# Decoder kernel: norms that subtract the mean itself, and Fourier weight products over the nonzero blocks

## The chip, the cores and the metric

The kernel runs on the eight cores of one Trainium2 chip. Every core does the same program on an eighth of the rows, and no core waits for another. The metric is the device time of the slowest core in microseconds; the profile is one such execution.

## What is computed

Two decoder layers on `x` of 64 x 64 x 256, in 32 bits, six steps in all: attention of 16 heads with a distance bias, attention of one wide head over context and new keys, a quantised feed-forward with gelu, attention by Fourier products, quantised cross attention of 16 heads, and eight experts of which each row uses two, with a shared one. Each step's result is added to `x` and normed, without weights:

```python
def _layernorm(x, axis=-1, eps=1e-05):
    m = jnp.mean(x, axis=axis, keepdims=True)
    v = jnp.var(x, axis=axis, keepdims=True)
    return (x - m) / jnp.sqrt(v + eps)
```

In the Fourier attention `q = x @ W_q.T` and `kv = x @ W_kv.T` are cut into 16 heads of 16 values, and each head's 16 values are transformed (`jnp.fft.fft`), normed, summed along the sequence, multiplied and transformed back.

## The kernel before

A core has 512 rows, in four tiles of 128 (`NT`). Each of six stages (ALIBI, WIDE, FFN, FOURIER, CROSS, EXPERTS) does its steps for tile 0 to 3, and the stages of different tiles overlap: while tile 0 is in WIDE, tile 2 is still in ALIBI. The order is not left to chance: the table `DUE` gives each step of each engine, for each tile, a due time, and `schedule` sorts an engine's steps by it. An engine then issues its list in that order, and each step waits on semaphores counted up by the steps it needs. A step that waits holds up everything behind it on its engine. SP issues nearly all DMAs by a list of the same kind.

A norm has these steps. VectorE: "stats" (L327), "moments" (L330, mean and variance into `mv`), "minus_mean" (L333, the mean times -1 into `minus`). GpSimd: "rstd" (L345 adds eps, L347 raises to the power -0.5) and "apply" (L355: the row plus `minus`, times `rs`), which waits for two semaphores, `negated` of L333 and `rstd` of L347, and releases the next stage of that tile. There are six norms for four tiles, so 24 of each.

"prepare fourier" 0 and 1 (L581) make the weights that take `x` straight to the transformed q and kv: `f_wq` or `f_wkv`, by halves of 128 rows (`f`) and 128 columns (`c`), times the transform matrix `dft`, whose 256 columns stand in 16 groups of 16 heads (column 16 j + h). Each of the two is four matmuls of 256 columns, two summed in PSUM for each `c`. They stand in TensorE's list at 18.9 and 23.7; "fourier" 2 and 3 (L587) make the weights of the way back.

Around them stand, on TensorE, ALIBI's "qk" (L802, projections of q and k), "scores" (L760), "values" (L843), "probs" (L815, transposes of probabilities) and "weighed" (L859, probabilities by values; moving operand `k.vb[:, p, bt, :, n, :]`, two runs of 17 columns); on VectorE the masked keys (L970) and the largest values of the FFN's weights (L522); on ScalarE the queries (L898) and the copy of the turned probabilities (L906). "split" cuts the experts' weights into two 16-bit parts: ScalarE's "high" makes both `w_hi` (L656) and the scaled copy (L657), GpSimd's "low" the difference (L662), and SP loads the next piece when "low" has freed a buffer. "gate_up" (L1621) is the experts' first product, six matmuls for each unit.

Of the kernel before, what the change touches and what calls it, by code (L numbers as in the profile page):

```python
# [18 lines left out]
P = 128  # L19
# [53 lines left out]
def landed(u, n=1):  # L73
# [85 lines left out]
        ("split", "high"): (11.3, 16.9, 22.7, 30.4, 32.6, 33.9, 37.6, 38.8, 41.4, 44.6, 52.6, 57.5, 58.9, 60.7,  # L159
            67.8, 68.7, 69.6, 78.3, 79.6, 82, 92.2, 93.8, 101.3, 102.2, 113.7, 117.6, 123.9, 124.7, 144.2,  # L160
            145.9, 150.1, 154.8),
    },
    "vector": {
        (ALIBI, "keys"): (7.7, 13.7, 23.5, 34.8),
# [4 lines left out]
        (ALIBI, "projected"): (32.1, 44.8, 50.1, 59.5),  # L169
        (ALIBI, "stats"): (32.5, 45.2, 50.6, 59.9),  # L170
        (ALIBI, "moments"): (33.5, 46.2, 51, 60.7),
        (ALIBI, "minus_mean"): (34.7, 47.9, 51.2, 61.4),
        (WIDE, "keys"): (44.3, 52.8, 58.9, 69.3),
        (WIDE, "max"): (47.5, 54.2, 61.6, 71.2),
        (WIDE, "minus_max"): (47.8, 54.5, 61.9, 72.6),
# [2 lines left out]
        (WIDE, "sum"): (56.6, 62.2, 68.5, 78.5),  # L178
        (WIDE, "stats"): (57.7, 62.7, 69, 79),
        (WIDE, "moments"): (58.2, 63.2, 69.7, 79.4),  # L180
        (WIDE, "minus_mean"): (59.3, 63.4, 71, 79.6),
        (FFN, "x_max"): (60.9, 65.7, 71.8, 81.3),
        (FFN, "x_inverse"): (61.3, 66.1, 72.3, 81.8),
        (FFN, "out_scale"): (63.5, 66.6, 75.3, 84.7),
# [7 lines left out]
        (FFN, "sum"): (74, 83.3, 89.6, 95.2),  # L192
        (FFN, "stats"): (74.5, 83.8, 90.1, 96),
        (FFN, "moments"): (75.1, 84.5, 90.5, 96.5),
        (FFN, "minus_mean"): (75.4, 84.8, 92, 98),
        (FOURIER, "norms"): (81.9, 91, 98.1, 107.2),
        (FOURIER, "invert"): (82.6, 82.9, 83.7, 84.1, 84.4, 84.6, 84.9, 86.2, 92.1, 92.5, 92.9, 93.1, 93.3, 94,
            94.2, 95.7, 100, 100.2, 100.4, 100.6, 100.9, 101.1, 101.3, 101.8, 108.1, 108.3, 108.7, 109.2, 109.4,
# [6 lines left out]
        (FOURIER, "minus_mean"): (93.2, 105.7, 110.3, 120.9),  # L205
# [17 lines left out]
        (CROSS, "minus_mean"): (121, 133.2, 151.1, 172.3),  # L223
# [16 lines left out]
        (EXPERTS, "minus_mean"): (171.2, 205.4, 212.8, 213.6),  # L240
# [52 lines left out]
        ("prepare", "heads_scales"): (42.8,),  # L293
        ("prepare", "ffn_turned"): (40.1,),
        ("prepare", "ffn_spread"): (42.1,),
    },
}

# [8 lines left out]
class Norm:  # L307


    def __init__(self, k, name):  # L310
        self.r, self.bn = k.sb(name + "_sum", [P, 2, D]), k.sb(name + "_bn", [P, 2, 6])
        self.mv, self.rs = k.sb(name + "_mv", [P, 2, 2]), k.sb(name + "_rstd", [P, 2, 1])
        self.minus = k.sb(name + "_minus_mean", [P, 2, 1])
        self.sum, self.stats, self.moments, self.negated, self.eps, self.rstd, self.x_ready = (
            k.sem(f"{name}_{n}") for n in ("sum", "stats", "moments", "negated", "eps", "rstd", "x_ready"))


def count(ph, u):
# [4 lines left out]
def norm_vector(k, dve, ph, part, u):  # L323
    ln, p = k.ln[ph % 2], u % 2
    if part == "stats":
        dve.wait_ge(ln.sum, count(ph, u))
        dve.bn_stats(ln.bn[:, p, :], ln.r[:, p, :]).then_inc(ln.stats, 1)  # L327
    if part == "moments":
        dve.wait_ge(ln.stats, count(ph, u))
        dve.bn_aggr(ln.mv[:, p, :], ln.bn[:, p, :]).then_inc(ln.moments, 1)  # L330
    if part == "minus_mean":
        dve.wait_ge(ln.moments, count(ph, u))
        dve.tensor_scalar(ln.minus[:, p, :], ln.mv[:, p, 0:1], -1.0, None, ALU.mult).then_inc(ln.negated, 1)  # L333


def wait_sum(k, eng, ph, u):
# [13 lines left out]
def norm_apply(k, pool, ph, u, out):  # L350

    ln, p = k.ln[ph % 2], u % 2
    pool.wait_ge(ln.negated, count(ph, u))
    pool.wait_ge(ln.rstd, count(ph, u))
    pool.tensor_scalar(out, ln.r[:, p, :], ln.minus[:, p, :], ln.rs[:, p, :], ALU.add, ALU.mult).then_inc(ln.x_ready, 1)  # L355


def wait_rows(k, eng, ph, t):
# [53 lines left out]
def setup(k):  # L412
# [153 lines left out]
    def tensor(e, part, i):  # L566
        if part == "ffn_turned":

            e.wait_ge(s_fam, 5)
            e.wait_ge(k.four_done, 3)  # L570
            e.transpose(AMAX_T, amax[:, 0:2], k.ident).then_inc(s_gm, 1)
        if part == "ffn_spread":
            e.wait_ge(s_fam, 7)
            e.matmul(GMAX, k.ones[0:2, :], top_diag[:], start=True, stop=True).then_inc(s_gm, 1)
        if part == "fourier":

            e.wait_ge(k.loaded["four"], 16)
            if i < 2:
                for c in range(KC):
                    for f in range(KC):  # L580
                        m = e.matmul(ps[:, 4 + i, c * D:(c + 1) * D],  # L581
                                     four[("f_wq", "f_wkv")[i]][:, f, c * P:(c + 1) * P],
                                     four["dft"][:, f, :], start=(f == 0), stop=(f == KC - 1))
            else:
                for c in ((0, 1), (2,))[i - 2]:
                    for f in range(KC):
                        m = e.matmul(ps[:, 4 + i, c % 2 * D:(c % 2 + 1) * D], four["idft"][:, f, c * P:(c + 1) * P],  # L587
                                     four["f_wo"][:, f, :], start=(f == 0), stop=(f == KC - 1))
            m.then_inc(s_mm, 1)
# [50 lines left out]
def split_weights(k):  # L640

    nc = k.nc
    w_in = [k.sem(f"sw_in_{n}") for n in range(STAGED)]
    s_scaled, k.w_lo_done = k.sem("sw_scaled"), k.sem("sw_lo")
    k.w_hi, k.w_lo = k.sb("w_hi", [P, EW], F16), k.sb("w_lo", [P, EW], F16)
    we = k.sb("w_staged", [P, STAGED, EC])

    def sync(e, part, i):
        if past(i - STAGED + 1):
            e.wait_ge(k.w_lo_done, i - STAGED + 1)  # L650
        e.dma_start(we[:, i % STAGED, :], k.io["experts"][i]).then_inc(w_in[i % STAGED], 16)

    def scalar(e, part, i):
        e.wait_ge(w_in[i % STAGED], 16 * (i // STAGED + 1))
        staged = we[:, i % STAGED, :]
        nc.scalar.activation(k.w_hi[:, i * EC:(i + 1) * EC], staged, ACT.Copy, scale=W_SCALE).then_inc(s_scaled, 1)  # L656
        nc.scalar.activation(staged, staged, ACT.Copy, scale=W_SCALE).then_inc(s_scaled, 1)  # L657

    def gpsimd(e, part, i):
        cols = slice(i * EC, (i + 1) * EC)  # L660
        e.wait_ge(s_scaled, 2 * (i + 1))
        e.tensor_tensor(k.w_lo[:, cols], we[:, i % STAGED, :], k.w_hi[:, cols], ALU.subtract).then_inc(k.w_lo_done, 1)  # L662

    return {"sync": sync, "scalar": scalar, "gpsimd": gpsimd}
# [20 lines left out]
def heads_attention(k, ph, cross):  # L685
# [53 lines left out]
    def tensor(e, part, t):  # L739
# [42 lines left out]
        if part == "qk":  # L782
# [12 lines left out]
            for dst, wt in ((QT, None if cross else k.a0["wq"]), (K, wk)):  # L795
                if wt is None:
                    continue
                if t == 0 and not cross and dst is K:
                    e.wait_ge(k.loaded["a0_k"], 16)
                for c in range(KC):  # L800
                    for i in range(KC):
                        m = e.matmul(dst[:, c * P:(c + 1) * P], wt[:, i, c * P:(c + 1) * P], s.xt[:, u, i, :],  # L802
                                     start=(i == 0), stop=(i == KC - 1))
            m.then_inc(s.kproj, 1)
        if part == "probs":

# [56 lines left out]
    def scalar(e, part, t):  # L863
# [23 lines left out]
        if part == "keys":  # L887
# [638 lines left out]
def experts(k, ph):  # L1526
# [55 lines left out]
    def tensor(e, part, i):  # L1582
# [24 lines left out]
        if part == "gate_up":  # L1607
# [8 lines left out]
            if past(i - 1):  # L1616

                e.wait_ge(s.hidden, i - 1)
            for a, c in PARTS:
                for n in range(KC):  # L1620
                    m = e.matmul(GU[i % 2][:, 0:2 * FE], xt[:, u % 2, a, n, :], gu[c][:, n, unit, :],  # L1621
                                 start=(a + c + n == 0), stop=(a == 1 and n == KC - 1))
            m.then_inc(s.gate_up, 1)
# [163 lines left out]
def decoder_kernel(nc, io):  # L1787
    with ExitStack() as ctx:
# [39 lines left out]
        def _(e):  # L1828
# [5 lines left out]
            warm(WARMING)  # L1834
            for phase, part, t in schedule("tensor"):
                phases[phase]["tensor"](e, part, t)
                if (phase, part, t) == (ALIBI, "qk", 0):
                    warm(WARMING_AGAIN)


# [100 lines left out]
```

## Time and profile before

| what | us |
|---|---|
| median of three runs | 226.98 |
| the runs | 225.72, 253.91, 226.98 |
| the profiled execution | 225.11 |
| its span, on the slowest core (core 1) | 223.1 |
| span of the fastest core (core 0) | 219.9 |

The span runs from the first to the last instruction of a core, the time of an execution from launch to end, so it lies a little above. The profile is that of core 1 where no other core is named. A 32-bit matmul appears as two rows of the profile, so a count x8 is four matmuls. "PEclk" and "clock" are TensorE's granted clock, 1.00 being 2.4 GHz.

### The profile page before, as it was taken

Reading aid. Unit: us, or ns where it says so; the run is one execution under the profiler, and the core shown is the slowest. Engines: PE = TensorE matmul, PEld = TensorE weight load, DVE = VectorE, ACT = ScalarE, POOL = GpSimd, SP = SyncE. Lnnn points to the kernel's source line nnn. Section 1 sums busy time; section 2 is a strip of 40 time slices with the busy share of each in tenths; the row PEclk is TensorE's granted clock in tenths of the full one; section 3 lists DMA queues with packets and bytes.
Section 4 is the critical chain, followed back from the end, with each engine's and each line's share of the span. In section 5 each row is a group of like instructions: output and inputs, shape, how many; then the busy total and the mean of one; then the engine's idle time right before and its main releaser. Section 6 shows DMA issues by size and latency. Waiting matters only on the chain.

```text
span 223.1 us, 5190 instructions; the slowest of 8 cores (219.9 to 223.1 us)
## 1 busy us (share of the span) xinstructions
PE 202.9 (91%) x1863; PEld 157.8 (71%) x1863; DVE 151.8 (68%) x480; ACT 132.7 (59%) x303; POOL 104.9 (47%) x156
## 2 busy tenths in 40 slices
PE   8869999999999877878998798999999999999990
PEld 8747879889787554556577676678877777777780
DVE  0345399883788979989999798597448746733722
ACT  2133539998889988474865799539834332333410
POOL 2017316777377757886643945576622313020203
PEclk9995899999999999999999999999999999999998
DMA  6999993249612031212201000220000000000001
GB/s 136 274 328 286 287 275 100 88 104 334 215 37 75 10 97 37 55 56 79 64 1 40 0 3 0 76 62 18 0 3 0 3 0 0 3 25 0 3 24 50
DMA packets 10170, 18.10 MB, mean 81 GB/s; under 512 B 1824, under 2 KB 9120, under 8 KB 9632
## 3 DMA queue, kind: packets, MB, share of 16 engines
q1 hardware_dynamic: 10000, 17.75, 26.8%
q8 instruction: 15, 0.25, 0.4%
q14 instruction: 11, 0.09, 0.1%
q10 hardware_dynamic: 144, 0.01, 0.1%
HBM read 17.23 MB, written 0.52 MB: 80 GB/s over the span
## 4 chain that ended last, share of the span: by engine, by line
PE 40%; issue 4%; ACT 3%; POOL 2%; DVE 2%; POOLq 0%; ACTq 0%
PE ps L1621 19%; PE ps L1648 8%; PE ps L1633 3%; PE ps L760 2%; PE ps L859 1%; PE ps L843 1%; PE ps L815 1%; PE ps L802 1%; PE ps L1594 1%; POOL ln_odd_rstd L347 1%; PE ps L792 0%; ACT h_q_t L898 0%; POOL w_lo L662 0%; DVE w_c L991 0%; ACT w_staged L657 0%
## 5 line engine op out<-in xcount | busy, mean ns | idle before, releaser
L1621 PE MATMUL ps<-w_hi,shared 128*128 128x352 f16 x192 | 41.9, 313 | 0.0
L662 POOL TENSOR_TENSOR w_lo<-w_staged,w_hi 128x400 f16<-128x400 f32 x32 | 29.9, 944 | 14.8 <-ACT w_staged L657 14.8
L1657 ACT ACTIVATE ex_silu<-ps 128x176 f32<-128x176 f32 x48 | 15.2, 318 | 32.6 <-PE ps L1621 31.6
L1684 DVE SCALAR_TENSOR_TENSOR shared<-ex_silu,ex_coefs,ps 128x176 f32<-128x176 f32 x48 | 18.8, 395 | 15.3 <-ACT ex_silu L1657 14.7
L1027 POOL TENSOR_TENSOR h_scores<-h_scores,h_row_max 128x512 f32<-128x512 f32 x16 | 17.1, 1072 | 22.9 <-DVE h_row_max L942 22.6
L1648 PE MATMUL ps<-w_hi,shared 128*128 128x256 f16 (+1 forms) x136 | 25.2, 273 | 0.0
L1621 PEld LDWEIGHTS ps<-w_hi,shared 128*128 128x128 f16 x192 | 17.9, 98 | 7.8 <-issue 0.6
L1621 PE MATMUL ps<-w_lo,shared 128*128 128x352 f16 x96 | 22.2, 312 | 0.0
L1696 DVE TENSOR_TENSOR shared<-ps,shared 128x512 f16<-128x512 f32 (+1 forms) x20 | 12.1, 606 | 9.5 <-ACT shared L1672 9.3
L1648 PE MATMUL ps<-w_lo,shared 128*128 128x256 f16 (+1 forms) x68 | 18.5, 272 | 0.0
L656 ACT ACTIVATE w_hi<-w_staged 128x400 f16<-128x400 f32 x32 | 17.2, 536 | 0.0
L657 ACT ACTIVATE w_staged<-w_staged 128x400 f32<-128x400 f32 x32 | 17.0, 532 | 0.0
L1648 PEld LDWEIGHTS ps<-w_hi,shared 128*128 128x128 f16 (+1 forms) x136 | 13.3, 98 | 2.9 <-issue 1.0
L1565 POOL TENSOR_TENSOR ex_router<-euler,ex_router 128x9 f32<-128x9 f32 x4 | 7.3, 1818 | 16.2 <-DVE ex_router L1709 16.2
L1672 ACT CAST shared<-ps 128x512 f16<-128x512 f32 (+1 forms) x20 | 10.4, 518 | 7.6 <-PE ps L1633 6.9
L345 POOL TENSOR_SCALAR ln_odd_rstd<-ln_odd_mv 128x1 f32<-128x1 f32 x12 | 2.7, 226 | 25.7 <-DVE ln_odd_mv L330 25.6
L760 PE MATMUL ps<-h_k_masked,h_q_t 32*64 32x128 f32 x256 | 11.1, 289 | 3.2 <-ACT h_q_t L898 2.5
L1621 PEld LDWEIGHTS ps<-w_lo,shared 128*128 128x128 f16 x96 | 9.4, 98 | 4.9
L906 ACT COPY h_probs_t<-ps 128x512 f32<-128x512 f32 x16 | 9.3, 586 | 4.8 <-PE ps L815 4.8
L760 PEld LDWEIGHTS ps<-h_k_masked,h_q_t 32*64 32x64 f32 x256 | 7.1, 136 | 6.6 <-PE ps L760 2.6
L919 ACT ACTIVATE h_scores<-h_scores 128x512 f32<-128x512 f32 x16 | 10.0, 631 | 1.8 <-POOL h_scores L1027 1.6
L942 DVE TENSOR_REDUCE h_row_max<-h_scores 128x8 f32<-128x512 f32 x16 | 10.8, 680 | 0.2
(225 smaller groups left out, 511.7 us busy)
## 6 DMA issues: line engine op xcount, KB each, us to landing
w_staged<-in_experts SPq DMA_DIRECT2D x32, 200.0 KB, 2.7
shared<-in_ffn SPq DMA_DIRECT2D x1, 2048.0 KB, 11.6
shared<-in_four SPq DMA_DIRECT2D x1, 1920.0 KB, 13.3
w_late<-in_late SPq DMA_DIRECT2D x1, 1487.0 KB, 8.9
w_c<-in_c SPq DMA_DIRECT2D x1, 1024.0 KB, 7.5
h_x_t<-in_x_t SPq DMA_DIRECT2D x4, 128.0 KB, 10.0
early<-in_a_vo SPq DMA_DIRECT2D x1, 512.0 KB, 6.7
x_res<-in_x SPq DMA_DIRECT2D x1, 512.0 KB, 12.8
```

Source lines behind the costliest of these rows:

```text
L656: nc.scalar.activation(k.w_hi[:, i * EC:(i + 1) * EC], staged, ACT.Copy, scale=W_SCALE).then_inc(s_scaled, 1)
L657: nc.scalar.activation(staged, staged, ACT.Copy, scale=W_SCALE).then_inc(s_scaled, 1)
L662: e.tensor_tensor(k.w_lo[:, cols], we[:, i % STAGED, :], k.w_hi[:, cols], ALU.subtract).then_inc(k.w_lo_done, 1)
L760: m = e.matmul(S[64 * bt:64 * bt + 64, rg, at:at + P], s.qt[rows, p, c, 64 * bt:64 * bt + 64], s.kt[rows, c, :, 64 * bt:64 * bt + 64], sta ...
L942: e.tensor_reduce(s.mx[:, u % 2, heads], halves(u, half), X, ALU.max).then_inc(s.maxed, 1)
L1027: e.tensor_tensor(halves(u, half), halves(u, half), largest, ALU.subtract).then_inc(s.shifted, 1)
L1621: m = e.matmul(GU[i % 2][:, 0:2 * FE], xt[:, u % 2, a, n, :], gu[c][:, n, unit, :], start=(a + c + n == 0), stop=(a == 1 and n == KC - 1))
L1648: m = e.matmul(Y, ht[0:rows, a, n, :], dn[c][0:rows, n, :], start=(n + a + c == 0), stop=(a == 1 and n == NH - 1))
L1657: nc.scalar.activation(act[:, i % 2], GU[i % 2][:, 0:FE], ACT.Silu, scale=LOGIT).then_inc(s.silu, 1)
L1672: nc.scalar.copy(ht[0:rows, 0, n0:n0 + nn, :], HT[0:rows, 0:nn * P].rearrange("p (n i) -> p n i", n=nn)).then_inc(s.ht_out, 1)
L1684: e.scalar_tensor_tensor(out=h[:, u % 2, unit * FE:(unit + 1) * FE], in0=act[:, i % 2], scalar=co[:, u % 2, min(unit, E8):min(unit, E8) + ...
L1696: e.tensor_tensor(ht[0:rows, 1, n0:n0 + nn, :], HT[0:rows, 0:nn * P].rearrange("p (n i) -> p n i", n=nn), ht[0:rows, 0, n0:n0 + nn, :], AL ...
```

## The change

The norm's "minus_mean" is dropped, with its semaphore and its buffer; "apply" subtracts the mean that "moments" wrote, and waits for `rstd` alone. In "prepare fourier" 0 and 1 a half `f` of the rows belongs to eight of the sixteen heads, and only the columns of these heads are multiplied: each matmul moves 16 runs of 8 columns and writes 16 runs of 8 columns in PSUM, with no sum over `f`. Four steps are cut in two list entries: ScalarE's "high" into "high" and "scaled", its cross "keys" into "keys" and "queries", TensorE's ALIBI "qk" into "qk" and "k", and "gate_up" into "gate_up" and "gate_up_end" of three matmuls each. Each second half is due 0.05 after its first.

```diff
-        (ALIBI, "minus_mean"): (34.7, 47.9, 51.2, 61.4),
...
+        (CROSS, "queries"): (100.15, 112.55, 121.95, 134.55),
...
+        (ALIBI, "k"): (5.35, 11.85, 21.55, 32.25),
...
-    if part == "minus_mean":
-        dve.wait_ge(ln.moments, count(ph, u))
-        dve.tensor_scalar(ln.minus[:, p, :], ln.mv[:, p, 0:1], -1.0, None, ALU.mult).then_inc(ln.negated, 1)
...
-    pool.wait_ge(ln.negated, count(ph, u))
     pool.wait_ge(ln.rstd, count(ph, u))
-    pool.tensor_scalar(out, ln.r[:, p, :], ln.minus[:, p, :], ln.rs[:, p, :], ALU.add, ALU.mult).then_inc(ln.x_ready, 1)
+    pool.tensor_scalar(out, ln.r[:, p, :], ln.mv[:, p, 0:1], ln.rs[:, p, :], ALU.subtract,
+                       ALU.mult).then_inc(ln.x_ready, 1)
...
                 for c in range(KC):
                     for f in range(KC):
-                        m = e.matmul(ps[:, 4 + i, c * D:(c + 1) * D],
-                                     four[("f_wq", "f_wkv")[i]][:, f, c * P:(c + 1) * P],
-                                     four["dft"][:, f, :], start=(f == 0), stop=(f == KC - 1))
+
+                        of_f = [m.rearrange("p (j h) -> p j h", h=H)[:, :, H // KC * f:H // KC * (f + 1)]
+                                for m in (ps[:, 4 + i, c * D:(c + 1) * D], four["dft"][:, f, :])]
+                        m = e.matmul(of_f[0], four[("f_wq", "f_wkv")[i]][:, f, c * P:(c + 1) * P], of_f[1],
+                                     start=True, stop=True)
...
     def scalar(e, part, i):
-        e.wait_ge(w_in[i % STAGED], 16 * (i // STAGED + 1))
+        if part == "high":
+            e.wait_ge(w_in[i % STAGED], 16 * (i // STAGED + 1))
         staged = we[:, i % STAGED, :]
-        nc.scalar.activation(k.w_hi[:, i * EC:(i + 1) * EC], staged, ACT.Copy, scale=W_SCALE).then_inc(s_scaled, 1)
-        nc.scalar.activation(staged, staged, ACT.Copy, scale=W_SCALE).then_inc(s_scaled, 1)
+        if part == "high":
+            nc.scalar.activation(k.w_hi[:, i * EC:(i + 1) * EC], staged, ACT.Copy,
+                                 scale=W_SCALE).then_inc(s_scaled, 1)
+        if part == "scaled":
+            nc.scalar.activation(staged, staged, ACT.Copy, scale=W_SCALE).then_inc(s_scaled, 1)
...
+        if part in ("gate_up", "gate_up_end"):
+            u, unit = divmod(i, NU)
+            for a, c, n in GATE_UP_STEPS[part]:
+                m = e.matmul(GU[i % 2][:, 0:2 * FE], xt[:, u % 2, a, n, :], gu[c][:, n, unit, :],
+                             start=(a + c + n == 0), stop=(a == 1 and n == KC - 1))
+            if part == "gate_up_end":
+                m.then_inc(s.gate_up, 1)
```

## Rows read from the trace of the kernel before

**Rows 1.** The list of cores: span, mean granted TensorE clock.

```profile
core 0: 219.9 us, clock 0.994
core 1: 223.1 us, clock 0.982
```

**Rows 2.** Timeline of TensorE on core 0, 18 to 28 us: start, us, instruction.

```profile
18.68 1.99 PE L581 MATMUL ps<-shared 128*128 128x256 f32 x8
20.51 0.60 PE L815 MATMUL ps<-w_a_small,h_scores 128*128 128x128 f32 x4
20.95 1.95 PE L802 MATMUL ps<-h_x_t,early 128*128 128x128 f32 x16
22.74 0.60 PE L815 MATMUL ps<-w_a_small,h_scores 128*128 128x128 f32 x4
23.17 1.89 PE L581 MATMUL ps<-shared 128*128 128x256 f32 x8
25.00 1.13 PE L859 MATMUL ps<-v_pairs,h_probs_t 128*64 128x34 f32 x32
```

**Rows 3.** Timeline of TensorE on core 1, 19 to 29.5 us.

```profile
19.95 3.78 PE L581 MATMUL ps<-shared 128*128 128x256 f32 x8
23.53 0.73 PE L815 MATMUL ps<-w_a_small,h_scores 128*128 128x128 f32 x4
...
28.14 1.13 PE L859 MATMUL ps<-v_pairs,h_probs_t 128*64 128x34 f32 x32
```

**Rows 4.** Window of core 1: PE, PEld, DVE, ACT, POOL busy; PEclk; DMA; GB/s.

```profile
20.00:22.00 2.00, 2.00 (x6) 1.64 (x6) 1.20 (x3) 0.73 (x2) 1.85 (x3) 0.50 1.31 289
```

**Rows 5.** Windows of core 1 by stage, columns as in rows 4.

```profile
45.00:80.00 35.00, 32.88 (x284) 26.82 (x284) 27.25 (x93) 31.18 (x74) 22.70 (x34) 1.00 0.44 132
80.00:126.00 46.00, 39.32 (x321) 27.64 (x322) 40.94 (x137) 31.72 (x64) 30.96 (x49) 1.00 0.16 45
126.00:212.00 86.00, 84.04 (x785) 62.93 (x784) 55.59 (x193) 46.12 (x113) 32.16 (x43) 1.00 0.04 13
```

**Rows 6.** Timeline of ScalarE on core 0, 24 to 25 us.

```profile
24.36 0.59 ACT L906 COPY h_probs_t<-ps 128x512 f32<-128x512 f32 x1
```

**Rows 7.** Window of L333 alone on core 1: length, VectorE busy, PEclk, DMA, GB/s.

```profile
30.00:120.00 90.00, 2.18 (x15) 1.00 0.32 96
```

**Rows 8.** Timeline of VectorE on core 1, around 37 and 218 us.

```profile
37.28 0.14 DVE L333 TENSOR_SCALAR ln_even_minus_mean<-ln_even_mv 128x1 f32<-128x1 f32 x1
37.34 0.86 DVE L970 SCALAR_TENSOR_TENSOR h_k_masked<-ps,w_a_tiny 128x256 f32<-128x256 f32 x2
...
218.14 0.14 DVE L333 TENSOR_SCALAR ln_odd_minus_mean<-ln_odd_mv 128x1 f32<-128x1 f32 x1
218.26 0.43 DVE L327 BATCH_NORM_STATS2 ln_odd_bn<-ln_odd_sum 128x6 f32<-128x256 f32 x1
```

**Rows 9.** Line 333, who waited for it: idle us in total, times.

```profile
  POOL x_res L355: 1.6, 4
  POOL ex_out L355: 1.4, 1
```

**Rows 10.** Timeline of GpSimd on core 1, 50 to 69 us; idle time in brackets.

```profile
51.25 0.55 POOL L355 TENSOR_SCALAR x_res<-ln_even_sum,ln_even_minus_mean,ln_even_rstd 128x256 f32<-128x256 f32 x1 [0.47 <-DVE ln_even_minus_mean L333]
...
67.50 0.22 POOL L345 TENSOR_SCALAR ln_odd_rstd<-ln_odd_mv 128x1 f32<-128x1 f32 x1
67.80 0.57 POOL L347 TENSOR_TENSOR ln_odd_rstd<-ln_odd_rstd,minus_half 128x1 f32<-128x1 f32 x1
68.55 0.55 POOL L355 TENSOR_SCALAR x_res<-ln_odd_sum,ln_odd_minus_mean,ln_odd_rstd 128x256 f32<-128x256 f32 x1 [0.18 <-POOL ln_odd_rstd L347]
```

**Rows 11.** Timeline of SP on core 0, 14 to 24 us: DMA issues.

```profile
18.57 0.43 SPq L477 DMA_DIRECT2D shared<-in_ffn  x1
```

**Rows 12.** DMA issues on core 0: KB each, median us from issue to landing.

```profile
shared<-in_ffn SPq DMA_DIRECT2D x1, 2048.0 KB, 10.5
```

**Rows 13.** Timeline of VectorE on core 0, 29 to 31 us.

```profile
29.79 1.21 DVE L522 TENSOR_REDUCE ffn_amax<-shared 128x1 f32<-128x1024 f32 x1
```

More of the change, by code:

```diff
@@ L161 @@
             145.9, 150.1, 154.8),
+        ("split", "scaled"): (11.35, 16.95, 22.75, 30.45, 32.65, 33.95, 37.65, 38.85, 41.45, 44.65, 52.65, 57.55, 58.95, 60.75, 67.85, 68.75, 69.65, 78.35, 79.65, 82.05, 92.25, 93.85, 101.35, 102.25, 113.75, 117.65, 123.95, 124.75, 144.25, 145.95, 150.15, 154.85),
+        (CROSS, "queries"): (100.15, 112.55, 121.95, 134.55),
     },
@@ L180 @@
         (WIDE, "moments"): (58.2, 63.2, 69.7, 79.4),
-        (WIDE, "minus_mean"): (59.3, 63.4, 71, 79.6),
         (FFN, "x_max"): (60.9, 65.7, 71.8, 81.3),
@@ L194 @@
         (FFN, "moments"): (75.1, 84.5, 90.5, 96.5),
-        (FFN, "minus_mean"): (75.4, 84.8, 92, 98),
         (FOURIER, "norms"): (81.9, 91, 98.1, 107.2),
@@ L204 @@
         (FOURIER, "moments"): (92.8, 102.9, 110, 120),
-        (FOURIER, "minus_mean"): (93.2, 105.7, 110.3, 120.9),
         (CROSS, "x_max"): (94.7, 106.5, 111.9, 122.5),
@@ L222 @@
         (CROSS, "moments"): (120.8, 132.7, 150.9, 172.1),
-        (CROSS, "minus_mean"): (121, 133.2, 151.1, 172.3),
         (ROUTING, "x_low"): (124, 137.1, 159.2, 178.3),
@@ L239 @@
         (EXPERTS, "moments"): (168, 189, 203.1, 213.4),
-        (EXPERTS, "minus_mean"): (171.2, 205.4, 212.8, 213.6),
         ("prepare", "heads_scale"): (24.3,),
@@ L295 @@
         ("prepare", "ffn_spread"): (42.1,),
+        (ALIBI, "k"): (5.35, 11.85, 21.55, 32.25),
+        (EXPERTS, "gate_up_end"): (125.05, 125.95, 132.25, 133.15, 135.35, 137.65, 138.75, 140.05, 140.95, 142.95, 144.35, 145.45, 148.35, 150.55, 153.55, 154.45, 156.15, 160.35, 161.25, 162.55, 163.45, 164.75, 167.45, 168.35, 169.65, 172.25, 173.15, 174.45, 176.65, 177.75, 180.15, 181.05, 182.85, 183.75, 185.05, 185.95, 187.35, 189.55, 190.45, 193.05, 193.95, 196.55, 197.85, 198.75, 201.45, 202.75, 203.65, 205.05),
     },
@@ L312, in __init__ @@
         self.mv, self.rs = k.sb(name + "_mv", [P, 2, 2]), k.sb(name + "_rstd", [P, 2, 1])
-        self.minus = k.sb(name + "_minus_mean", [P, 2, 1])
-        self.sum, self.stats, self.moments, self.negated, self.eps, self.rstd, self.x_ready = (
-            k.sem(f"{name}_{n}") for n in ("sum", "stats", "moments", "negated", "eps", "rstd", "x_ready"))
+        self.sum, self.stats, self.moments, self.eps, self.rstd, self.x_ready = (
+            k.sem(f"{name}_{n}") for n in ("sum", "stats", "moments", "eps", "rstd", "x_ready"))
 def count(ph, u):
@@ L794, in tensor @@
                 e.wait_ge(k.loaded["a0_q"], 16)
[L795 to L799, printed above, removed]
+            if not cross:
                 for c in range(KC):
                     for i in range(KC):
-                        m = e.matmul(dst[:, c * P:(c + 1) * P], wt[:, i, c * P:(c + 1) * P], s.xt[:, u, i, :],
-                                     start=(i == 0), stop=(i == KC - 1))
+                        e.matmul(QT[:, c * P:(c + 1) * P], k.a0["wq"][:, i, c * P:(c + 1) * P], s.xt[:, u, i, :],
+                                 start=(i == 0), stop=(i == KC - 1))
+        if part == ("qk" if cross else "k"):
+            if t == 0 and not cross:
+                e.wait_ge(k.loaded["a0_k"], 16)
+            for c in range(KC):
+                for i in range(KC):
+                    m = e.matmul(K[:, c * P:(c + 1) * P], wk[:, i, c * P:(c + 1) * P], s.xt[:, u, i, :],
+                                 start=(i == 0), stop=(i == KC - 1))
             m.then_inc(s.kproj, 1)
@@ L896, in scalar @@
                 m.then_inc(s.k_out, 1)
+        if part == ("queries" if cross else "keys"):
             for c in range(KC):
@@ L1558, in experts @@
     PARTS = ((0, 0), (0, 1), (1, 0))
+    GATE_UP_STEPS = {name: [(a, c, n) for a, c in PARTS for n in range(KC)][at] for name, at in (
+        ("gate_up", slice(0, 3)), ("gate_up_end", slice(3, 6)))}
     LINKS = 12
@@ L1618, in tensor @@
                 e.wait_ge(s.hidden, i - 1)
[L1619 to L1623, printed above, removed]
+        if part in ("gate_up", "gate_up_end"):
[5 more added lines that the diff above has]
+                m.then_inc(s.gate_up, 1)
         if part == "turned":
@@ L1836, in _ @@
                 phases[phase]["tensor"](e, part, t)
-                if (phase, part, t) == (ALIBI, "qk", 0):
+                if (phase, part, t) == (ALIBI, "k", 0):
                     warm(WARMING_AGAIN)
```

## The prediction

> **What bounds the kernel now.** I read the list of cores first. The reported time is that of the slowest core, and the cores differ: core 0 needs 219.9 us, core 1 223.1 us [rows 1]. The reader should ask where these 3.2 us arise, because that tells what a microsecond is worth. TensorE's timelines of the two cores answer it: core 0 starts the first weighing of tile 0 (L859) at 25.00 us, core 1 at 28.14 us, 3.14 us later [rows 2, 3]. So almost the whole difference is there at 25 us, and nothing in the 190 us behind it wins any of it back. The windows name its cause: between 20 and 22 us core 1 was granted half the clock (1.2 GHz, 0.50 of 2.4) [rows 4], and the group L581 takes about twice as long there as on core 0 [rows 2, 3]. Time saved on TensorE around 20 us should therefore reach the end nearly undiminished.
>
> Next the windows by stage [rows 5]. From 126 to 212 us TensorE is busy for 84.04 of 86 us: there only TensorE's own work counts. From 80 to 126 us VectorE leads (40.94 of 46 us, TensorE 39.32); from 45 to 80 us TensorE and ScalarE are close (32.88 and 31.18 of 35). In these two stages many chains of four tiles wait on one another, and a shorter step is worth something between nothing and its whole length.
>
> **The change, part by part. Fourier products.** "prepare fourier" 0 and 1 (L581) multiply f_wq and f_wkv by the transform matrix. Each is four 32-bit matmuls of 256 moving columns, and each matmul makes two rows, so eight rows. On core 0 the first group runs from 18.68 to the next start at 20.51: 1.83 us, 0.229 us a row [rows 2]. After the edit each matmul moves 128 columns. The sixteen rows of L802 with 128 columns take 20.95 to 22.74, 1.79 us, 0.112 us each [rows 2]; eight of these are 0.90 us. The saving is 1.83 - 0.90 = 0.93 us at full clock. On core 1, where the group takes 3.58 us (19.95 to 23.53) at half clock [rows 3], 1.79 us go, but TensorE then does other work at half clock until the clock returns, so I count 0.93 there too.
>
> The first group delays everybody: TensorE takes its list in order, and behind the group stand the transposes of tile 0's probabilities (L815) and tile 2's projection (L802). The second group (23.17 to 25.00) I cost at nothing. Its cover is ScalarE: L859 behind it waits for ScalarE's copy L906, which ends at 24.36 + 0.59 = 24.95 us [rows 6], where the group ends at about the same time. L906 stands behind the queries of tile 2, which come from the projection ahead of the second group. A shorter second group only leaves TensorE waiting some 0.9 us for L906. Without that cover it would be worth another 0.93.
>
> The new operands are strided: runs of 8 columns out of every 16, in the moving matrix and in PSUM. L859 has a moving operand in two runs of 17 columns and needs 1.13 us for 32 rows of 34 columns, 0.035 us a row [rows 2], which is 1.04 ns a column, against 0.112/128 = 0.87 ns for L802: stepping over gaps on the reading side costs little. No row has a gapped output. I bound it by 0.112 us a row (no penalty) and 0.229 (as slow as 256 columns, no gain), and take 0.112, since an output of eight neighbours is far nearer to a plain one than to single columns. The Trainium skill, page "PSUM — Partial Sum Buffer", section Specifications (TRN2), speaks against the edit: any non-contiguous access pattern slows matmuls significantly. The Trainium skill, page "Advanced Engine Details and Errata", section Memory Cachelines, adds that for best throughput every two consecutive elements should be contiguous, which runs of eight are. By the first of these sentences the term would be 0 or a loss, by the second 0.93; no row here shows which.
>
> **Norms.** The 24 negations of the mean (L333) go from VectorE; 15 lie between 30 and 120 us [rows 7]. One costs not its 0.14 us but the time to the next start: 0.06 us in one place (37.28 to 37.34), 0.12 in another (218.14 to 218.26) [rows 8]. The 15 make 0.9 to 1.8 us of VectorE time if all count, nothing if other engines lead. VectorE leads from 80 to 120 us, where by even spread 15 x 40/90, about 7 lie: 0.4 to 0.8 us. I take 0.5; bounds 0 and 1.8.
>
> On GpSimd the apply (L355) has one wait fewer. It starts 0.18 us after the power L347 ends even where the mean was long ready (68.55), and in five cases GpSimd sits idle for L333: 1.6 us in four of them, as at 51.25, and 1.4 us in one of the last stage [rows 9, 10]. L347 itself, with a single wait on the instruction ahead, starts 67.80 - (67.50 + 0.22) = 0.08 us behind it [rows 10]. I expect 0.08 for L355 too: 0.1 us earlier in the usual case, 1.6/4 - 0.08 or about 0.3 in the four late ones. The fifth releases only a store beside the experts' matmuls. If all four late ones stood on the path it would be 1.2 us, if none, 0; I take one late and one usual, 0.4 us. No row shows the apply with a subtraction; the whole apply is 0.55 us [rows 10], a tenth more would be 0.05 us each, and since only the arithmetic operation differs I take 0. VectorE's bn_aggr of two tiles on cannot overtake the reading of the mean, as its sum waits for that apply.
>
> At the end the last tile's statistics lose tile 2's negation ahead of them (218.14) [rows 8], but they wait for the sum just before it anyway: between 0 and 0.12; I take 0.05.
>
> **Split steps.** "scaled", "queries", "k" and "gate_up_end" take due times 0.05 behind their first halves, and all other times are multiples of 0.1, so no instruction of any engine's list, and none of SP's or GpSimd's DMAs, passes another. "scaled" drops a wait that "high" just ahead has already made. Nothing is covered; nothing is moved: 0, with no bound other than that.
>
> **Sum.** 0.93 + 0.5 + 0.4 + 0.05 = 1.9 us. The profiled execution took 225.11 us (its span 223.1), so 223.2 us by its own count. The three runs shown are 225.72, 226.98 (the median) and 253.91; the profiled one lies 0.6 and 1.9 below the first two. I place the new time 1.9 below the middle of 225.11, 225.72 and 226.98, which is 225.9: **224.0 us**.
>
> **Rivals.** *The Fourier gain is caught by a transfer* (0.18). The load of the FFN weights is issued at 18.57 on core 0 and lands 10.5 us later, at 29.07 [rows 11, 12]; VectorE's first use of it (L522) starts at 29.79 with no wait [rows 13]. Only 0.7 of 0.93 us fit in on that core; if the norm terms are hidden as well, 0 to 0.7 us are left, 225.2 to 225.9. Against it: the slowest core is one that reaches L859 3.14 us later, with as much more room [rows 2, 3].
>
> *Gapped matmuls are slow* (0.13), the other side. At 0.229 us a row the Fourier term is 0 and the time 225.0. At double that, each group takes 3.66, the first loses 1.83, and the second, tied with L906 now, loses 1.83 too: 3.7 less 0.95 for the norms, 228.6. It is slower than before from a row of (1.83 x 2 + 0.95)/16 = 0.29 us on, by more than 2% from about 0.57. L859's 0.035 us speaks against it on the reading side only. The Trainium skill's page "PSUM — Partial Sum Buffer" (Specifications (TRN2)) speaks for it.
>
> *The clock stays low longer* (0.08). Core 1 ran at half clock through the first group, and the edit takes work away just there and leaves a wait behind the second. What half clock cost core 1 in all is at most the 3.2 us between the cores; half as much again on the slowest core is 1.6: 225.6. Against it: TensorE has further work ready at once behind the first group.
>
> *The slowest core is spared its half-clock stretch* (0.11). Core 0 shows what that is worth: half to all of 3.2 us off 224.0 is 220.8 to 222.4.
>
> **How the numbers follow.** The forecast, a gain of 1 to 3 us (223 to 225), has 0.5. The range of 8 in 10 takes in the hidden cases above and part of the spared one below: 221.8 to 227.0. A measurement of this kernel can tell about 2%, 4.5 us. Faster by more than that needs under 222.4: most of the spared case and a little of the forecast's edge, 0.12. Slower by more needs over 231.5, only the far end of the gapped rival: 0.03. Within 2%: 0.85.
>
> **What would show it.** Right: L581's successor with 128-column operands, eight rows from start to next start in about 0.9 us at full clock (1.8 at half), TensorE waiting some 0.9 us for L906 behind the second group; L859 of tile 0 about 0.9 us earlier at equal clock; 456 instead of 480 VectorE instructions; L355 0.08 us behind L347, never ended by VectorE. Wrong: rows of 0.2 us or more with 128 columns; L522 waiting for the FFN load; L355 still 0.18 behind L347; or L859 earlier and the spans of cores at full clock unchanged, which would refute that time at 20 us lasts to the end.

## The result, and the profile after

| what | before | after |
|---|---|---|
| median, us | 226.35 (224.18 to 253.91, four runs) | 235.84 (234.54 to 236.28, four runs) |
| ratio after to before | | 1.047, 95% interval 1.042 to 1.052 |
| the profiled execution, its span | 225.11, 223.1 | 235.65, 233.7 |
| GpSimd busy on the profiled core | 104.9 | 121.8 |

The ratio is taken from fast runs alone; the run of 253.91 us, in a slower state of the chip, is not one of them. The change makes the kernel 4.7% slower; the prediction was 224.0 us, in a range of 221.8 to 227.0. Every core is slower, by 8 to 13 us. The list of cores (span, mean granted TensorE clock; of before [rows 1]):

```profile
core 2: 233.7 us, clock 0.968
...
core 7: 229.9 us, clock 0.986
```

Core 7 is the one to set beside core 0 of before (219.9 us): neither shows a half-clock stretch in its first 100 us. TensorE's timeline of core 7, 18 to 28 us, answers to [rows 2]:

```profile
19.35 1.16 PE L578 MATMUL ps<-shared 128*128 128x128 f32 x8 [1.00 <-DMA shared<-in_four]
20.35 0.60 PE L818 MATMUL ps<-w_a_small,h_scores 128*128 128x128 f32 x4
...
23.05 1.06 PE L578 MATMUL ps<-shared 128*128 128x128 f32 x8
24.88 1.13 PE L862 MATMUL ps<-v_pairs,h_probs_t 128*64 128x34 f32 x32 [0.78 <-ACT h_probs_t L910]
```

Here the change does what was predicted of it. The first group (L578, in before L581) takes 1.00 us to the next start, for 1.83 before. Behind the second one TensorE waits 0.78 us for ScalarE's copy. From the start of the first group to the first weighing (L862) it is 5.53 us, for 6.32 in before; the weighing itself comes only 0.12 us earlier than 25.00, because the group began later, behind a load. The loss is elsewhere, in GpSimd's groups of the apply (busy us, mean ns of one, then idle time before them). Two groups of the kernel before, for the same rows:

```profile
L355 POOL TENSOR_SCALAR x_res<-ln_even_sum,ln_even_minus_mean,ln_even_rstd 128x256 f32<-128x256 f32 x12 | 7.3, 607 | 1.8 <-POOL ln_even_rstd L347 0.9 <-DVE ln_even_minus_mean L333 0.9
L355 POOL TENSOR_SCALAR x_res<-ln_odd_sum,ln_odd_minus_mean,ln_odd_rstd 128x256 f32<-128x256 f32 x8 | 4.4, 554 | 1.5 <-DVE ln_odd_minus_mean L333 0.8 <-POOL ln_odd_rstd L347 0.7
```

And after:

```profile
L348 POOL TENSOR_SCALAR x_res<-ln_even_sum,ln_even_mv,ln_even_rstd 128x256 f32<-128x256 f32 x12 | 15.3, 1279 | 0.7
L348 POOL TENSOR_SCALAR x_res<-ln_odd_sum,ln_odd_mv,ln_odd_rstd 128x256 f32<-128x256 f32 x8 | 9.9, 1236 | 0.6
```

The idle time fell as predicted, from 1.8 and 1.5 us to 0.7 and 0.6, and none of it is put down to a wait on VectorE. But one apply takes 1.24 us instead of 0.55. With 24 of them that is about 24 x 0.68 = 16.3 us more of GpSimd. For 20 of them the next stage of the tile waits; the last four write the output. GpSimd's timeline, core 0 of before (some rows left out):

```profile
35.07 0.56 POOL L355 TENSOR_SCALAR x_res<-ln_even_sum,ln_even_minus_mean,ln_even_rstd 128x256 f32<-128x256 f32 x1
...
124.81 0.55 POOL L355 TENSOR_SCALAR x_res<-ln_even_sum,ln_even_minus_mean,ln_even_rstd 128x256 f32<-128x256 f32 x1
136.52 0.55 POOL L355 TENSOR_SCALAR x_res<-ln_even_sum,ln_even_minus_mean,ln_even_rstd 128x256 f32<-128x256 f32 x1 [0.18 <-POOL ln_even_rstd L347]
```

and core 7 of after:

```profile
34.96 1.24 POOL L348 TENSOR_SCALAR x_res<-ln_even_sum,ln_even_mv,ln_even_rstd 128x256 f32<-128x256 f32 x1
...
130.91 1.24 POOL L348 TENSOR_SCALAR x_res<-ln_odd_sum,ln_odd_mv,ln_odd_rstd 128x256 f32<-128x256 f32 x1
132.14 1.23 POOL L348 TENSOR_SCALAR x_res<-ln_even_sum,ln_even_mv,ln_even_rstd 128x256 f32<-128x256 f32 x1
145.95 1.23 POOL L348 TENSOR_SCALAR x_res<-ln_even_sum,ln_even_mv,ln_even_rstd 128x256 f32<-128x256 f32 x1
```

The first apply ends at 35.63 before and 36.20 after, 0.6 us later; the one at 124.81 and 132.14 ends 8.0 us later; the next 10.1 us later; the span is 10.0 us longer. So the loss gathers between 36 and 137 us, where four tiles wait on one another, and nothing is added in the stretch of pure expert matmuls behind it. Most of the last 2 us of it goes with a fall of TensorE's clock, as the run with the norm edit alone will show. Core 7 of after, TensorE:

```profile
133.52 0.41 PE L1600 MATMUL ps<-w_a_small,x_res 128*128 128x128 f32 x2 [1.30 <-POOL x_res L348]
133.86 1.88 PE L760 MATMUL ps<-h_k_masked,h_q_t 32*64 32x128 f32 x32
```

and its windows (PE, PEld, DVE, ACT, POOL busy; PEclk; DMA; GB/s):

```profile
132.00:134.00 2.00, 0.70 (x14) 0.45 (x14) 1.59 (x6) 0.30 (x3) 1.37 (x2) 1.00 0.04 8
134.00:136.00 2.00, 1.91 (x39) 1.30 (x37) 1.33 (x4) 2.00 (x5) 0.00 (x0) 0.66 0.00 0
136.00:138.00 2.00, 2.00 (x8) 1.05 (x7) 1.97 (x8) 1.52 (x3) 1.39 (x1) 0.50 0.00 0
```

TensorE waits 1.30 us for two long applies that stand one behind the other, and runs at 1.2 GHz (0.50) soon after. All eight cores of after show such a stretch between 134 and 144 us; none of before does. The windows by stage put the same in sums. The same stretch of time now holds less of the program, 285 rows of TensorE for 321: for 80 to 126 us on the profiled core, beside [rows 5], TensorE fell from 39.32 to 36.10, VectorE from 40.94 to 37.09, and GpSimd rose from 30.96:

```profile
80.00:126.00 46.00, 36.10 (x285) 24.30 (x288) 37.09 (x122) 29.30 (x59) 33.41 (x45) 1.00 0.21 46
```

GpSimd is still not the busiest engine of that stage; its step is on every tile's path.

### The profile page after: what moved, and what is told of

The parts are those of the page before. It is cut to its first block, busy times and chain, and to the rows that moved or that the text cites. A ratio compares the mean times of both kernels' runs of the same rounds, so it can differ in the third digit from the quotient of the medians.

```text
span 233.7 us, 5142 instructions; the slowest of 8 cores (229.9 to 233.7 us)
## 1 busy us (share of the span) xinstructions
PE 204.9 (88%) x1861; PEld 159.0 (68%) x1863; DVE 151.8 (65%) x456; ACT 133.0 (57%) x303; POOL 121.8 (52%) x156
## 4 chain that ended last, share of the span: by engine, by line
PE 37%; POOL 7%; DVE 5%; issue 2%; ACT 1%; POOLq 1%; DVEq 0%
PE ps L1628 19%; PE ps L1656 10%; PE ps L1641 3%; POOL x_res L348 3%; POOL h_scores L1031 1%; PE ps L760 1%; PE ps L846 1%; POOL ln_odd_rstd L341 1%; PE ps L1600 1%; POOLq L1796 1%; POOL ln_even_rstd L341 0%; PE ps L862 0%; POOL w_lo L662 0%; PE ps L776 0%; POOL ln_odd_rstd L339 0%
## 5 line engine op out<-in xcount | busy, mean ns | idle before, releaser
L1628 PE MATMUL ps<-w_hi,shared 128*128 128x352 f16 x192 | 43.1, 320 | 0.0
L1628 PE MATMUL ps<-w_lo,shared 128*128 128x352 f16 x96 | 22.8, 320 | 0.0
L348 POOL TENSOR_SCALAR x_res<-ln_even_sum,ln_even_mv,ln_even_rstd 128x256 f32<-128x256 f32 x12 | 15.3, 1279 | 0.7
```

The source lines that it names most:

```text
L348: pool.tensor_scalar(out, ln.r[:, p, :], ln.mv[:, p, 0:1], ln.rs[:, p, :], ALU.subtract, ALU.mult).then_inc(ln.x_ready, 1)
```

## The experiments

Theory A: the subtraction makes GpSimd's apply slow, and the longer apply is all of the loss. Its rivals: the Fourier edit (B), the new operand or the missing wait (C).

**The norm edit alone** (the kernel before with the norm's part of the diff):

> The kernel before with the norm edit alone: no negation, no wait for it, the apply subtracts the mean; Fourier products and steps as before. Theory A (the price of the subtraction on GpSimd, 1.24 us an apply where the addition takes 0.55): as slow as the whole change, 234 to 237 us, apply rows of about 1.23 us. Theory B (the Fourier edit is what costs, through the wait behind its shorter groups and the half-clock stretches that cores show at about 28 us): about as before, 224 to 228 us.

Measured: 236.61 us, ratio 1.0505 (1.0438 to 1.0572). The group of the odd norms:

```profile
L344 POOL TENSOR_SCALAR x_res<-ln_odd_sum,ln_odd_mv,ln_odd_rstd 128x256 f32<-128x256 f32 x8 | 9.9, 1238 | 0.6
```

The whole loss is in the norm edit; B is out as its cause. The cores of this run also part the loss in two. Behind the first apply the kernel before needs 184.3 to 184.5 us on every core without a late half-clock stretch. Here core 5, which has none, needs 192.2 (37.71 to 229.9), and cores 0 to 3, each with one at 134 to 142 us, need 193.5 to 193.8. So the longer applies cost 7.9 us there by themselves, and a stretch some 1.5. The first apply adds 0.7 more: from the first weighing to its end it is 11.32 us on most cores, and 10.62 in before.

**The same with an addition:**

```diff
-    ... ln.mv[:, p, 0:1], ln.rs[:, p, :], ALU.subtract, ALU.mult)
+    ... ln.mv[:, p, 0:1], ln.rs[:, p, :], ALU.add, ALU.mult)
```

> As the norm edit alone, but the apply adds the mean where it should subtract it, so the normed rows are shifted; all else of the edit is there: no negation, the one wait, and the scalar read straight from the pair that the moments write. Theory A (price of the subtraction): apply rows of 0.55 us and a time of 225 to 226.5 us, 0 to 1 us below the kernel before. Rival C (the scalar read from the pair of mean and variance is what makes the apply slow, or the wait that is gone): as slow as the norm edit with the subtraction, 234 to 237 us.

Measured: 226.89 us, ratio 1.0049 (0.9981 to 1.0116).

```profile
L344 POOL TENSOR_SCALAR x_res<-ln_odd_sum,ln_odd_mv,ln_odd_rstd 128x256 f32<-128x256 f32 x8 | 4.4, 554 | 0.6
```

Same operands, same single wait, 554 ns instead of 1238: C is out, and the operation alone sets the price. The run also prices the rest of the norm edit. With 24 negations and 24 waits gone the time is not seen to fall; the interval leaves room for a gain of 0.4 us at most. On a core of each without a half-clock stretch, the span ends 184.3 us behind the first apply before (35.63 to 219.9) and 184.4 us behind it here (35.65 to 220.0).

**The addition issued twice:**

```diff
+    pool.tensor_scalar(out, ..., ALU.add, ALU.mult).then_inc(ln.once, 1)
+    pool.wait_ge(ln.once, count(ph, u))
     pool.tensor_scalar(out, ..., ALU.add, ALU.mult).then_inc(ln.x_ready, 1)
```

> As the run that adds the mean, but each of the 24 applies is issued twice with the same operands, the second waiting for the first, and only the second releases the next stage; the rows are shifted as there. Two additions of 0.55 us with a wait between take about 1.2 us, as long as one subtraction. Theory A, if the time of the apply is all that counts: as slow as the norm edit with the subtraction, within 1 us of it (233 to 237). If something else of the subtraction costs (a port it shares with VectorE, say), clearly less: 226 to 230.

Measured: 235.33 us, ratio 1.0435 (1.0379 to 1.0492). The second of the two:

```profile
L346 POOL TENSOR_SCALAR x_res<-ln_odd_sum,ln_odd_mv,ln_odd_rstd 128x256 f32<-128x256 f32 x8 | 4.4, 554 | 0.8
```

This is 1.3 us below the norm edit alone, where I had expected to be within 1 of it; the two intervals overlap. A longer step made of additions costs about as much as a subtraction, so its length is what costs. The half-clock stretch at 135 to 143 us is on six cores of this run, and on none of the run with single additions: it goes with the longer step, whatever makes it long.

**The subtraction with everything else kept:**

```diff
-        dve.tensor_scalar(ln.minus[:, p, :], ln.mv[:, p, 0:1], -1.0, None, ALU.mult)
+        dve.tensor_scalar(ln.minus[:, p, :], ln.mv[:, p, 0:1], 1.0, None, ALU.mult)
-    ... ln.minus[:, p, :], ln.rs[:, p, :], ALU.add, ALU.mult)
+    ... ln.minus[:, p, :], ln.rs[:, p, :], ALU.subtract, ALU.mult)
```

> The kernel before with both waits, the VectorE instruction of minus_mean and all the rest kept: that instruction now multiplies the mean by 1 and the apply subtracts it. Only the operation of the apply differs. Theory A (the subtraction on GpSimd is slow by itself, and its time alone costs): apply rows of 1.24 us, 234 to 237 us. Rival (the price needs the scalar that stands in the pair of mean and variance, or the apply started behind one wait): rows of 0.55 us and 224 to 227 us.

Measured, in one run: 238.39 us, above the 234 to 237 expected, with

```profile
L355 POOL TENSOR_SCALAR x_res<-ln_odd_sum,ln_odd_minus_mean,ln_odd_rstd 128x256 f32<-128x256 f32 x8 | 9.9, 1233 | 1.5 <-DVE ln_odd_minus_mean L333 0.8 <-POOL ln_odd_rstd L347 0.7
```

Theory A again, from the other side: waits and negations as before, time lost all the same. The rest of the norm edit seems to be worth something here, though. Behind the first apply a core with one late half-clock stretch needs 195.5 us (core 2), where the norm edit alone needs 193.2 to 193.8. One execution doesn't settle that.

**The price by itself:** `FORMS` below, issued by GpSimd behind the last apply of tile 3.

```diff
...
+    FORMS = ((ALU.subtract, ALU.mult), (ALU.add, ALU.mult), (ALU.mult, ALU.add), (ALU.mult, ALU.subtract),
+             (ALU.subtract, None), (ALU.add, None))
...
```

> The kernel before, with six more GpSimd instructions behind the last apply, each 128x256 from the same rows with the same per-row scalars: subtract then multiply; add then multiply; multiply then add; multiply then subtract; subtract alone; add alone. What they write is used by nobody. Theory A: add-multiply 0.55 us, subtract-multiply 1.24. If the price is that of a subtraction in any place, multiply-subtract is about 1.2 too and subtract alone longer than add alone; if it is that of the first operation alone, multiply-subtract is 0.55. The time: before plus the length of the six, about 5 us, at the end.

Measured: 227.26 us in one run. GpSimd's timeline of core 6, from several short windows (a count x2 is two instructions in this order):

```profile
219.64 1.24 POOL L1579 TENSOR_SCALAR x_res<-ln_odd_sum,ln_odd_minus_mean,ln_odd_rstd 128x256 f32<-128x256 f32 x1
...
220.87 1.09 POOL L1579 TENSOR_SCALAR x_res<-ln_odd_sum,ln_odd_minus_mean,ln_odd_rstd 128x256 f32<-128x256 f32 x2
...
221.94 1.24 POOL L1579 TENSOR_SCALAR x_res<-ln_odd_sum,ln_odd_minus_mean,ln_odd_rstd 128x256 f32<-128x256 f32 x1
...
223.16 1.85 POOL L1579 TENSOR_SCALAR ln_even_sum<-ln_odd_sum,ln_odd_minus_mean 128x256 f32<-128x256 f32 x2
```

Subtract-multiply takes 1.24 us, add-multiply and multiply-add 0.54 each, multiply-subtract 1.24 again. So a subtraction in either place more than doubles the time. My expectation that subtract alone would be longer than add alone missed: the two take 1.85 us together, 0.9 each, longer than an addition and a multiplication in one instruction. The time missed too: I had expected about 5 us more, and it is 2.2 above the median before. On core 6 the kernel before goes on for 2.1 us behind its last apply (219.56 to 221.7), and the six run beside that.

**The Fourier edit alone:**

> The kernel before with the Fourier edit alone. Theory A: the edit gains on TensorE what its rows say, 0.9 us, so 225 to 226 us where no half-clock stretch is added. Theory B (the wait behind the shorter second group lets the clock fall at 28 us on cores that did not have it): 0.9 less up to 3.2 us more, 227 to 229 us, with PEclk 0.50 at about 28 us on some cores. The whole change's time (235.8) by this edit alone is expected by neither.

Measured: 225.99 us, ratio 1.003 (0.9974 to 1.0086): no gain, though the rows are as short as in after. TensorE on core 7:

```profile
21.93 1.06 PE L583 MATMUL ps<-shared 128*128 128x128 f32 x8
23.77 1.13 PE L860 MATMUL ps<-v_pairs,h_probs_t 128*64 128x34 f32 x32 [0.78 <-ACT h_probs_t L907]
```

The window 26 to 30 us of the same core, and VectorE on core 3:

```profile
26.00:30.00 4.00, 4.00 (x35) 3.24 (x24) 3.97 (x10) 1.24 (x4) 0.00 (x0) 0.57 0.87 259
```

```profile
31.18 1.22 DVE L522 TENSOR_REDUCE ffn_amax<-shared 128x1 f32<-128x1024 f32 x1 [1.50 <-DMA shared<-in_ffn]
```

Two rivals of the prediction take the gain here. On five of eight cores (0, 1, 4, 5, 7) TensorE falls to half clock between 26 and 32 us, behind the 0.78 us of waiting; no core of before does. On cores 0, 3 and 5 VectorE waits 1.3 to 2.2 us for the FFN weights, for which it never waited before. What each takes can be read from the start of the first weighing to the end of the first apply. In before this is 10.61 to 10.64 us on all eight cores. Here it is 10.62 on cores 2 and 6, which show neither; 12.16 to 12.21 on cores 1, 4 and 7 with the stretch alone; 12.17 on core 3 with the wait alone; and 12.21 and 12.94 on cores 5 and 0 with both. The wait is not only VectorE being early: on core 0 the load took 12.7 us from issue to landing, for 10.5 in before [rows 12]. Why it took longer is not shown.

**The first Fourier group alone**, the second left at 256 columns:

```diff
...
+                        to, by, own = ps[:, 4 + i, c * D:(c + 1) * D], four["dft"][:, f, :], i == 0
+                        if own:
+                            to, by = (m.rearrange(...)[:, :, H // KC * f:H // KC * (f + 1)] for m in (to, by))
...
```

> The kernel before with the Fourier edit on the first of the two groups alone; the second moves 256 columns as before, so that TensorE doesn't wait behind it. Theory D (the idle 0.8 us behind the second, shorter group brings the half-clock stretch at 26 to 32 us, which takes the gain back): no such stretch at 26 to 32 us on any core, first weighing 0.83 us earlier behind the start of the first group, and 0.5 to 0.8 us less than with both groups edited, 224.3 to 225.5 where the kernel before is at 225.2. Rival E (the stretch belongs to the moment, not to the wait): it is there on about half the cores again, and the time stays within 0.3 us of the kernel before. Rival F (the transfer of the FFN weights holds the gain): no stretch, but VectorE waits 1 us or more for that transfer on several cores, and the time stays as before.

Measured: 225.25 us, ratio 0.9973 (0.9932 to 1.0014). TensorE on core 4:

```profile
19.59 1.16 PE L585 MATMUL ps<-shared 128*128 128x128 f32 x8 [0.80 <-DMA shared<-in_four]
20.59 0.60 PE L818 MATMUL ps<-w_a_small,h_scores 128*128 128x128 f32 x4
...
23.30 1.89 PE L585 MATMUL ps<-shared 128*128 128x256 f32 x8
25.13 1.13 PE L862 MATMUL ps<-v_pairs,h_probs_t 128*64 128x34 f32 x32
```

No wait behind the second group, and PEclk is 1.00 on all eight cores in the window 26 to 30 us, where the run before had 0.57 to 0.78 on five. Theory D: the wait behind the shorter second group brought that stretch. Averaged over all cores and the runs compared, a core's span is 220.6 us here (10 runs), 221.45 in the kernel before (19 runs): 0.86 less, about the first group's worth. The mean of the slowest core falls less, from 223.2 to 222.7, and the metric is the slowest of eight.

**The FFN maxima moved back as well:**

```diff
-        ("prepare", "ffn_max"): (30.3, 33.6, 35.5, 36.7),
+        ("prepare", "ffn_max"): (33.55, 35.5, 36.6, 36.7),
```

> As the run with the first Fourier group alone, and VectorE's four FFN maxima (due 30.3, 33.6, 35.5, 36.7) put behind the first tile's statistics (33.55, 35.5, 36.6, 36.7), so that a late FFN transfer holds up no attention step and the first norm comes 1.2 us earlier. If all behind the first apply is as rigid as in the kernel before (184.3 us from the end of that apply to the end of the span, on cores without a later half-clock stretch), the whole shift shows: 1.2 to 2 us less than before, 223 to 224 us. If tiles 1 to 3 or the FFN preparation set the pace instead, 0 to 0.8 less.

Measured: 224.43 us, ratio 0.9971 (0.9928 to 1.0014), no more than without the move. Counted from the first weighing the first apply did not come earlier (10.62 to 10.63 us on all eight cores), since VectorE's sum ahead of it now waits for TensorE (core 2):

```profile
30.60 0.42 DVE L990 TENSOR_TENSOR ln_even_sum<-ps,x_res 128x256 f32<-128x256 f32 x1 [1.08 <-PE ps L829]
```

I had taken the maxima for the path; where the weights are there in time, they only fill VectorE's wait. Nor is all behind the first apply rigid, as one branch of the expectation had it: with the maxima moved back it takes 184.8 to 184.9 us on the six cores without a late stretch.

**Matmuls in an idle place.** TensorE's commonest half-clock stretch, at 16 to 24 us, follows a wait in before too. Core 1 of before:

```profile
16.18 1.88 PE L760 MATMUL ps<-h_k_masked,h_q_t 32*64 32x128 f32 x32 [1.63 <-ACT h_q_t L898]
```

Two kernels fill it, one with the first Fourier group's edit and one without:

```diff
+                if (phase, part, t) == (ALIBI, "qk", 1):
+                    warm(6)
```

> As the run with the first Fourier group alone, and six matmuls of 128 columns on ones (0.22 us each, 1.3 us in all, their result unused) behind the second tile's projections, where TensorE sits idle for 1.6 us at 14.6 to 16.3 us ahead of the half-clock stretch that four to seven of the eight cores show at 16 to 24 us. Theory G (the idle time brings that stretch): it is there on at most one or two cores, and the time falls by the 1.6 us that a stretch of 3.4 us costs, or twice that where the slowest core had two: 222 to 223.5 us. Rival H (the stretch comes with the matmuls of 32 rows or the transfers of that moment): as many cores as before show it, and the time is that of the first group alone, within 0.5 us.

> The kernel before with those six matmuls alone. Theory G: the stretch at 16 to 24 us is rare, 222.8 to 224 us, some 0.8 us above the run that has the first Fourier group's edit too. Rival H: as the kernel before, within 0.5 us.

Measured: 224.52 us, ratio 0.9971 (0.9935 to 1.0006) with the Fourier group, and 224.25 us, ratio 0.9966 (0.9942 to 0.999) without. Core 0 of the latter:

```profile
14.64 1.50 PE L1831 MATMUL ps<-ones 128*128 128x128 f32 x12
16.43 1.42 PE L760 MATMUL ps<-h_k_masked,h_q_t 32*64 32x128 f32 x32 [0.29 <-ACT h_q_t L898]
```

Theory G holds for the mechanism: no core of either kernel is at half clock at 16 to 24 us, against five of eight in before. It fails for the size: the time falls by 0.8 us, not by 1.6 or more. New stretches stand at 38 to 46 us, on three cores of the first kernel and one of the second, behind the next wait. Core 1 of the first kernel, TensorE and its window:

```profile
37.84 1.88 PE L763 MATMUL ps<-h_k_masked,h_q_t 32*64 32x128 f32 x32 [1.29 <-ACT h_q_t L901]
```

```profile
38.00:40.00 2.00, 1.91 (x36) 1.34 (x34) 1.79 (x5) 2.00 (x6) 1.73 (x3) 0.60 0.00 0
```

Part of the gain is caught by the load of the FFN weights, the prediction's first rival. VectorE waits for it on five cores with the six matmuls alone, for 0.2 to 1.1 us, and on seven with the Fourier group as well, for 0.2 to 2.4 us (core 4 of the former, core 1 of the latter):

```profile
31.14 1.22 DVE L522 TENSOR_REDUCE ffn_amax<-shared 128x1 f32<-128x1024 f32 x1 [1.10 <-DMA shared<-in_ffn]
```

```profile
31.35 1.22 DVE L522 TENSOR_REDUCE ffn_amax<-shared 128x1 f32<-128x1024 f32 x1 [2.38 <-DMA shared<-in_ffn]
```

From the first weighing to the first apply these two cores take 11.76 and 13.04 us, for 10.62: the wait comes back whole. The six matmuls alone are the only version whose interval lies below 1; it is 0.34% faster than before, and after is some 5% slower than it. The first Fourier group adds nothing to them: the mean span of a core is 220.9 us in both (12 runs each). So its 0.86 us above are not to be had on top.

## Why the prediction was wrong, step by step

**The step that failed** is the price of the apply: "No row shows the apply with a subtraction; the whole apply is 0.55 us, a tenth more would be 0.05 us each, and since only the arithmetic operation differs I take 0." It is +0.68 us each, more than the whole apply again, and 20 of the 24 release a tile's next stage. The upper bound was a guess of a tenth and not a row. A row for it was there; core 5 of before:

```profile
38.20 0.72 POOL L1044 TENSOR_TENSOR x_res<-x_res,w_a_small 128x256 f32<-128x256 f32 x1
```

An operation of the same size on GpSimd took 0.72 us with a single operation. From it the term reaches up to 0.17 x 24 = 4.1 us of GpSimd time, an estimate that still falls short of the measured 16.3 and of the 10 us that came of it, but it would have set a slower case beside the forecast. Rows with a subtraction on GpSimd were there as well, in another instruction (core 1 of before, busy us, mean ns):

```profile
L662 POOL TENSOR_TENSOR w_lo<-w_staged,w_hi 128x400 f16<-128x400 f32 x32 | 29.9, 944 | 14.8 <-ACT w_staged L657 14.8
L1027 POOL TENSOR_TENSOR h_scores<-h_scores,h_row_max 128x512 f32<-128x512 f32 x16 | 17.1, 1072 | 22.9 <-DVE h_row_max L942 22.6
```

These take 2.4 and 2.1 ns a column, and the addition of L1044 2.8, so they give no sign of a dear subtraction. The price seen here is that of the two-operation instruction with per-row scalars, and only a row of that instruction could have shown it.

**The rest of the norm edit**, -0.5 for the negations and -0.4 for the wait: the mechanism was seen as foretold (456 VectorE instructions, applies that never wait for VectorE), the worth was 0 in the run with the addition, and perhaps some 2 us beside the slow apply, by one execution of the run with all else kept. With the addition the lower bounds held: VectorE leads by busy time between 80 and 126 us, yet a tenth of a microsecond gained at its steps does not reach the end. At which waits it goes was not followed.

**The first Fourier group**, -0.93: 0.83 us by the rows (1.83 to 1.00), 0.86 by the mean span of the cores. Of gapped outputs the Trainium skill, page "PSUM — Partial Sum Buffer", section Specifications (TRN2), says that they slow matmuls significantly; the trace does not bear it out for runs of eight: 1.00 us for eight rows is 0.125 each, beside 0.112 for plain rows of 128 columns [rows 2]. That rival is out.

**The second group costed at nothing** was the other failure of a step. The wait of 0.8 us for ScalarE was foretold, but not what it brings on five of eight cores, and on four with the whole change: half clock at 26 to 32 us, 1.6 us lost. The rival "the clock stays low longer" named that wait and had 0.08; "the Fourier gain is caught by a transfer" had 0.18. Both happened, and together they leave the Fourier edit at nothing.

**Time at 20 us lasts to the end**: right for what a core of before is late by, and wrong for what the Fourier edit gains. The span of before ends 184.3 us behind the first apply on core 0 (35.63) and on core 1 (38.77) alike, and the first apply 10.63 us behind the first weighing. With the Fourier edit these 10.63 grow by up to 2.3 us, through the clock and the load, before the first apply.

**Split steps** at 0: right as far as it can be told. From the first apply to the end it is 193.7 us on core 7 of after (36.20 to 229.9) and 193.7 on core 0 of the norm edit alone, which has no split and no Fourier edit (37.84 to 231.5).

**The chances**: 0.03 for slower by over 2% came from one mechanism, gapped matmuls. The case that occurred was not among the rivals, because an unknown price had been set to 0 in a half sentence.

## What to carry to other kernels

A change of the arithmetic operation is a change of price until a row of the same instruction says otherwise. Bound it at least by the dearest row of that size on that engine, multiply by the count on the path before calling it small, and call the bound a guess: here the row gave 0.72 us and the truth was 1.24. One instruction issued behind the last step measures it. In this instruction on GpSimd, negating a per-row scalar on VectorE and adding is far cheaper than subtracting. Work removed in front of a wait turns into idle time of TensorE, and that can cost more than it gave, through the clock; work that comes earlier can meet a load that doesn't. Look for what each engine waits for next before counting the gain.

## What the runs showed of the hardware

GpSimd's two-operation instruction with per-row scalars at 128x256 in 32 bits takes 0.54 us for add-multiply and multiply-add, 1.24 us with a subtraction in either place, and 0.9 us with one operation alone.

The half-clock stretches of TensorE that were followed here stand behind waits of 0.7 to 1.9 us (0.68 ahead of the one on core 5 of before, 1.85 on core 1 of the subtraction with all else kept), though it is busy again when the clock falls; with the wait filled or removed, the stretch behind it is gone. The Trainium skill, page "TensorE: Matmul & The Clock Gate", Part 1, says that the low clock is the default and that activity releases it; these runs agree, as matmuls put into the wait took the stretch away on all eight cores. A stretch late in the program costs 1.6 us: core 5 of before, which has one, ends 185.9 us behind its first apply (36.33 to 222.2), where core 0 needs 184.3. Its window:

```profile
118.00:122.00 4.00, 4.00 (x35) 3.37 (x28) 3.37 (x8) 1.45 (x5) 1.46 (x2) 0.57 0.08 27
```

What decides on which cores a wait brings a stretch stays open: three of eight cores kept the full clock behind the same 0.78 us.
